# Ordering Silu and mean square on ScalarE in a quantised FFN loop, and another route for its last tile

## The chip, the cores and the metric

The kernel runs on one core of a Trainium2 chip. The metric is the device time of one execution in microseconds (us). The engines are TensorE (PE), VectorE (DVE), ScalarE (ACT), GpSimd (POOL) and the DMA queues; each executes its own instructions in the order of its program and waits on semaphores for the others.

## The reference

x is 4 x 512 tokens of 512 numbers. A first stage adds an expert FFN chosen by token id; it is not touched. The second stage, around which the change lies, adds a feed-forward block with quantised weights and activations:

```
def bitlinear158(x, w, b):
    xq = act_quant(rms_norm(x))     # per row: round(x * 127 / max|x|), 8 bits
    wq = weight_quant(w)            # -1, 0, 1 times a mean
    return xq @ wq.T + b

h = silu(bitlinear158(x, w1, b1))   # 512 -> 2048
h = gelu(h)
h = layer_norm(h, ln_g, ln_b)
x = x + bitlinear158(h, w2, b2)     # 2048 -> 512
```

## The kernel before

The 2048 tokens are 16 tiles of 128 rows (T = 16). The FFN loop goes over 8 pairs of tiles (PAIRS = 8); in pair n, A = 2n and B = 2n + 1. Each engine has its own loop over the pairs, written out by hand, and semaphores tie them together. For a tile:

- TensorE multiplies the quantised row with w1 into four PSUM banks (`ps_z`, banks 0 to 3), in two halves of 1024 columns (`first_half`, lines 1141 and 1144; the matmul of line 1144 adds the bias and closes a half). There is room for one tile, so a half waits until ScalarE has read the same half of the tile before it (`act_ok`).
- ScalarE applies Silu, one instruction for each half (`silu2`, line 554), then Gelu with the row sum (`gelu2`, line 559), then a sum of squares for the variance (`variance`, line 565). Silu and Gelu need a table load each (shown as ACT_TABLE_LOAD at their lines).
- VectorE centres and applies ln_g (`centre`, lines 922 and 925), GpSimd turns the variance into a reciprocal root (`norm3`, lines 419 and 421), VectorE scales and adds ln_b into `nrm` (`scale_shift`, line 930).
- For the second quantisation ScalarE takes the sum of squares of `nrm` (`mean_square`, line 572), GpSimd the reciprocal root (`norm4`, lines 425 and 427), VectorE the largest magnitude (`largest`, line 934), and from these the factor `qmul2` (`row_scale`, `quant_scale`, lines 939 to 946).
- GpSimd multiplies and rounds into `q2` (`quantise2`, line 431). TensorE transposes it in 16 blocks into PSUM banks 4 and 5 (`transpose_q2`, line 1155, `ps_t2`; one tile at a time, so B waits until A has been read out). VectorE moves it to SBUF (`evacuate_q2`, line 917), TensorE multiplies with w2 (`second_product`, line 1162), VectorE scales and adds the residual (`output`, line 954), GpSimd stores the rows by an indirect DMA (`store`, line 435).

The order of each engine's queue in one pair n:

- ScalarE: Silu of A, mean squares of the two tiles of the pair before, Silu of B, Gelu A and B, variance A and B. The last two mean squares stand behind the loop.
- VectorE: centre A and B, eviction of q2 of the previous B, scale_shift A, output of the previous A, scale_shift B, largest and row_scale A, output of the previous B, quant_scale A, then largest, row_scale and quant_scale of B, eviction of q2 of A.
- GpSimd: norm3 A and B, store of the previous A, norm4 A and B, store of the previous B, quantise A, quantise B.
- TensorE: first half of tile A + 4, transposes A, second half of A + 4, transposes B, second products of A and B, then both halves of tile B + 4. The first four tiles' products stand ahead of the loop; in the last two pairs there is none to add.

So ScalarE is a pair ahead of VectorE: when it applies Silu to the tiles of pair n, VectorE normalises those of pair n - 1.

Of the kernel before, what the change touches and what calls it, by code (L numbers as in the profile page):

```python
# [18 lines left out]
F16 = mybir.dt.float16  # L19
BF16 = mybir.dt.bfloat16  # L20
I32 = mybir.dt.int32
ALU = mybir.AluOpType
# [3 lines left out]
P = 128  # L26
# [5 lines left out]
T = TOKENS // P  # L32
# [5 lines left out]
MAGIC = 1.5 * 2.0 ** 23  # L38
HALF_BIAS = 1536.0
HALF_BITS = float(0x6600)  # L40
# [7 lines left out]
def build(nc, x, itok, ctx, w1, b1, ln_g, ln_b, w2, b2, out):  # L48
# [7 lines left out]
    with stack:  # L56
        def sb(name, shape, dt):
            return stack.enter_context(nc.sbuf_tensor(name, shape, dt))

        def sem(name):  # L60
            return stack.enter_context(nc.semaphore(name))
# [21 lines left out]
        def early(words):  # L83
# [34 lines left out]
        ident = sb("ident", [P, P], F16)  # L118
# [60 lines left out]
        hsum, negmu, ssq, ve3, rstd3, ssr, ve4, rms4, am2, amr2, amrec2, qmul2, a2 = (  # L179
            pair_s[:, 2 * n:2 * n + 2] for n in range(13))  # L180
# [3 lines left out]
        nrm = [stage[:, (2 + n) * F:(3 + n) * F] for n in range(2)]  # L184
# [3 lines left out]
        q2 = [w_raw[0][:, 2 * PIECE + n * F:2 * PIECE + (n + 1) * F] for n in range(2)]  # L188
        q2T = [w_raw[0][:, 2 * PIECE + 2 * F + n * F // 2:2 * PIECE + 2 * F + (n + 1) * F // 2].bitcast(F16) for n in range(2)]
# [13 lines left out]
        def odd_half(q):  # L203
            return q.bitcast(F16).rearrange("p (f a) -> p a f", a=2)[:, 0, :]

        q2_half = [odd_half(q) for q in q2]
# [4 lines left out]
        def bank(n, k=1):  # L211
            return ps[:, n * 512:(n + k) * 512]
# [12 lines left out]
        ps_cm = bank(3)[0:2, 256:256 + P]  # L225
        ps_z = bank(0, 4)
        ps_t2 = bank(4, 2).bitcast(F16)
        ps_o = [bank(6), bank(7)]

        tok_in, b1_in = sem("tok_in"), sem("b1_in")  # L230
# [23 lines left out]
        trq, q1T_ok, z_ok, act_ok = (sem(n) for n in ("trq", "q1T_ok", "z_ok", "act_ok"))  # L254
        gelu_ok, mu_ok, ssq_ok, ve3_ok, rstd3_ok = (sem(n) for n in ("gelu_ok", "mu_ok", "ssq_ok", "ve3_ok", "rstd3_ok"))
        cen_ok, nrm_ok, ssr_ok, ve4_ok, rms_ok = (sem(n) for n in ("cen_ok", "nrm_ok", "ssr_ok", "ve4_ok", "rms_ok"))
        am2_ok, amr2_ok, amrec2_ok, a2_ok, qmul2_ok = (sem(n) for n in ("am2_ok", "amr2_ok", "amrec2_ok", "a2_ok", "qmul2_ok"))
        q2_ok, tr2, q2T_ok, mmo, o_ok = (sem(n) for n in ("q2_ok", "tr2", "q2T_ok", "mmo", "o_ok"))

        CONSTS = 12  # L260
        HEAD = 8
        PAIRS = T // 2
# [19 lines left out]
        def after(eng, s, v):  # L282
            if v > 0:
                eng.wait_ge(s, v)  # L284
# [15 lines left out]
        def apart(eng, *waits):  # L300
            for w, v in waits:
                after(eng, w, v)
            eng.nop(nofuse=True)
# [30 lines left out]
        def _(pool):  # L334
# [82 lines left out]
            def norm3(t, p):  # L417
                apart(pool, (ssq_ok, t + 1))
                nc.gpsimd.tensor_scalar(ve3[:, p:p + 1], ssq[:, p:p + 1], 1.0 / F, EPS, ALU.mult, ALU.add).then_inc(ve3_ok, 1)  # L419
                pool.wait_ge(ve3_ok, t + 1)  # L420
                nc.gpsimd.tensor_tensor(rstd3[:, p:p + 1], ve3[:, p:p + 1], neghalf[:, 0:1], ALU.pow).then_inc(rstd3_ok, 1)  # L421

            def norm4(t, p):
                apart(pool, (ssr_ok, t + 1))
                nc.gpsimd.tensor_scalar(ve4[:, p:p + 1], ssr[:, p:p + 1], 1.0 / F, EPS, ALU.mult, ALU.add).then_inc(ve4_ok, 1)
                pool.wait_ge(ve4_ok, t + 1)
                nc.gpsimd.tensor_tensor(rms4[:, p:p + 1], ve4[:, p:p + 1], neghalf[:, 0:1], ALU.pow).then_inc(rms_ok, 1)

            def quantise2(t, p):
                apart(pool, (qmul2_ok, t + 1), (tr2, t - 1))  # L430
                nc.gpsimd.tensor_scalar(q2[p], nrm[p], qmul2[:, p:p + 1], MAGIC + HALF_BITS, ALU.mult, ALU.add).then_inc(q2_ok, 1)  # L431

            def store(t, p):
                pool.wait_ge(o_ok, t + 1)
                nc.gpsimd.indirect_dma_start(  # L435
                    out=out_rows, out_offset=bass.IndirectOffsetOnAxis(ap=gidx[:, t:t + 1], axis=0),
                    in_=o_sb[p], in_offset=None, bounds_check=TOKENS - 1, oob_is_err=False,
                ).then_inc(stored[p], 16)

            for n in range(PAIRS):  # L440
                A, B = 2 * n, 2 * n + 1
                norm3(A, 0)
                norm3(B, 1)
                if n:
                    store(A - 2, 0)
                norm4(A, 0)
                norm4(B, 1)
                if n:
                    store(B - 2, 1)
                quantise2(A, 0)  # L450
                quantise2(B, 1)
            store(T - 2, 0)
            store(T - 1, 1)

# [1 line left out]
        def _(act):  # L456
# [93 lines left out]
            def silu2(t, p):  # L550
                for half in range(2):
                    apart(act, (z_ok, 2 * t + half + 1), (cen_ok, t - 1), (ssq_ok, t - 1))
                    part = slice(half * F // 2, (half + 1) * F // 2)
                    nc.scalar.activation(hid[p][:, part], ps_z[:, part], ACT.Silu, scale=a1[:, t:t + 1]).then_inc(act_ok, 1)  # L554

            def gelu2(t, p):
                act.wait_ge(act_ok, 2 * t + 2)
                after(act, mu_ok, t - 1)
                nc.scalar.activation(hid[p], hid[p], ACT.Gelu, accum_out=hsum[:, p:p + 1]).then_inc(gelu_ok, 1)  # L559

            def variance(t, p):
                act.wait_ge(mu_ok, t + 1)
                after(act, ssq_ok, t)
                after(act, ssr_ok, t - p)
                nc.scalar.activation(squares, hid[p], ACT.Square, bias=negmu[:, p:p + 1],  # L565
                                     accum_out=ssq[:, p:p + 1]).then_inc(ssq_ok, 1)

            def mean_square(t, p):
                act.wait_ge(nrm_ok, t + 1)
                after(act, ssr_ok, t)  # L570
                act.wait_ge(ssq_ok, t - p + 2)
                nc.scalar.activation(squares, nrm[p], ACT.Square, accum_out=ssr[:, p:p + 1]).then_inc(ssr_ok, 1)  # L572

            for n in range(PAIRS):
                silu2(2 * n, 0)
                if n:
                    for p in range(2):
                        mean_square(2 * n - 2 + p, p)
                silu2(2 * n + 1, 1)
                for p in range(2):  # L580
                    gelu2(2 * n + p, p)
                for p in range(2):
                    variance(2 * n + p, p)
# [4 lines left out]
        def _(dve):  # L588
# [325 lines left out]
            def evacuate_q2(t, p):  # L914
                dve.wait_ge(tr2, t + 1)
                after(dve, mmo, t - 1)
                nc.vector.tensor_scalar(q2T[p], ps_t2, -HALF_BIAS, None, ALU.add).then_inc(q2T_ok, 1)  # L917

            def centre(t, p):
                dve.wait_ge(gelu_ok, t + 1)  # L920
# [20 lines left out]
            def quant_scale(t, p):  # L941
                dve.wait_ge(amr2_ok, t + 1)
                nc.vector.reciprocal(amrec2[:, p:p + 1], amr2[:, p:p + 1]).then_inc(amrec2_ok, 1)
                nc.vector.tensor_scalar(a2[:, p:p + 1], amr2[:, p:p + 1], 1.0 / 127.0, wmean[:, 1:2], ALU.mult, ALU.mult).then_inc(a2_ok, 1)
                dve.wait_ge(amrec2_ok, t + 1)
                nc.vector.tensor_scalar(qmul2[:, p:p + 1], amrec2[:, p:p + 1], 127.0, rms4[:, p:p + 1],  # L946
                                        ALU.mult, ALU.mult).then_inc(qmul2_ok, 1)
# [12 lines left out]
            for n in range(PAIRS):  # L960
                A, B = 2 * n, 2 * n + 1
                centre(A, 0)
                centre(B, 1)
                if n:
                    evacuate_q2(B - 2, 1)
                scale_shift(A, 0)
                if n:
                    output(A - 2, 0)
                scale_shift(B, 1)
                largest(A, 0)  # L970
                row_scale(A, 0)
                if n:
                    output(B - 2, 1)
                quant_scale(A, 0)
                largest(B, 1)
                row_scale(B, 1)
                quant_scale(B, 1)
                evacuate_q2(A, 0)
            evacuate_q2(T - 1, 1)
            output(T - 2, 0)  # L980
            output(T - 1, 1)

        @block.tensor
        def _(pe):
# [6 lines left out]
            for c in range(T):  # L991
                last = nc.tensor.matmul(ps_inv, one_row[:, c, :], one_tok[:, c, :], start=(c == 0), stop=(c == T - 1))
# [156 lines left out]
                    first_half(t, h)  # L1149

            def transpose_q2(t, p):
                pe.wait_ge(q2_ok, t + 1)
                after(pe, q2T_ok, t)
                for k in range(KF):
                    last = nc.tensor.transpose(ps_t2[:, k * P:(k + 1) * P], q2_half[p][:, k * P:(k + 1) * P], ident[:, :])  # L1155
                last.then_inc(tr2, 1)

            def second_product(t, p):
# [16 lines left out]
            for n in range(PAIRS):  # L1175
                A, B = 2 * n, 2 * n + 1
# [36 lines left out]
```

## Time and profile before

| | us |
|---|---|
| median of 3 runs | 398.78 |
| lowest, highest | 394.95, 399.75 |
| profiled execution | 395.99 |
| its span, first to last instruction | 394.3 |

The profiled execution is the one from which all rows come. Its times are us from the span's start; the FFN loop begins near 195 us, where the weights are ready. In a row of the timeline, the number in brackets is how long the engine stood idle just before, and what released it. A group of rows by line gives the number of instructions, their busy time, the mean of one and the idle time ahead of them.

### The profile page before, as it was taken

How to read it: one execution, taken by the hardware profiler on the slowest of the kernel's cores; microseconds unless marked ns; L12 is line 12 of the kernel's file. 1: busy time of each engine (PE TensorE's matmuls, PEld its weight loads, DVE VectorE, ACT ScalarE, POOL GpSimd, SP SyncE). 2: the span in 40 equal slices, each digit the busy share in tenths (PEclk: the TensorE clock that was granted, in tenths of full speed). 3: DMA queues.
4: the chain of work that ended last, by engine and by line, in shares of the span. 5: the costliest groups of instructions: out<-in, count | busy, mean ns of one | idle time of the engine just before them, and what ended most of it. 6: DMA issues, size and time to landing. Idle time of an engine off the chain costs nothing. (4 is left out here: it accounts for less than half of the span.)

```text
span 394.3 us, 6445 instructions
## 1 busy us (share of the span) xinstructions
PE 309.0 (78%) x1930; PEld 158.2 (40%) x1930; DVE 311.4 (79%) x537; ACT 284.8 (72%) x310; POOL 196.0 (50%) x246
## 2 busy tenths in 40 slices
PE   0339599999989888797694799898989898958273
PEld 0226265455545444454331243434344343424051
DVE  5769755689989999898625989798979797979921
ACT  3745947999967677466449999979888989985400
POOL 2470557366865742222401547646556657474622
PEclk9999989999999999899699799899989999986869
DMA  6827795100240240060560000000000101010101
GB/s 242 292 57 247 283 348 206 36 2 2 38 71 2 41 70 2 0 108 2 218 101 1 2 0 28 27 27 29 27 27 3 53 2 53 2 54 0 53 2 53
DMA packets 10064, 27.72 MB, mean 70 GB/s; under 512 B 1056, under 2 KB 1072, under 8 KB 9264
## 3 DMA queue, kind: packets, MB, share of 16 engines
q0 software_dynamic: 4672, 12.59, 13.0%
q1 hardware_dynamic: 5360, 14.72, 10.0%
q8 instruction: 18, 0.29, 0.3%
q14 instruction: 14, 0.11, 0.1%
HBM read 23.09 MB, written 4.19 MB: 69 GB/s over the span
## 5 line engine op out<-in xcount | busy, mean ns | idle before, releaser
L1141 PE MATMUL ps<-halves,q1T 128*128 128x512 f16 x256 | 65.8, 403 | 9.1 <-issue 7.2
L1162 PE MATMUL ps<-halves,stage 128*128 128x512 f16 x256 | 59.9, 391 | 2.6 <-DVE stage L917 2.6
L1041 PE MATMUL ps<-ct,hT 128*128 x228 | 57.7, 392 | 3.5 <-issue 2.0
L1041 PE MATMUL ps<-ct,gT 128*128 x228 | 53.1, 383 | 4.1 <-ACT gT L514 1.8
L435 POOL DMA_INDIRECT out_dram<-ct,gidx x16 | 26.3, 1646 | 41.1 <-DVE ct L954 33.5
L1141 PEld LDWEIGHTS ps<-halves,q1T 128*128 128x128 f16 x256 | 24.5, 103 | 44.6 <-issue 20.6
L554 ACT ACTIVATE stage<-ps,a 128x1024 f32<-128x1024 f32 x32 | 34.7, 1108 | 10.4 <-PE ps L1144 10.2
L1155 PE MATMUL ps<-ident,stage 128*128 128x128 f16 x256 | 21.4, 250 | 22.9 <-POOL stage L431 20.1
L1162 PEld LDWEIGHTS ps<-halves,stage 128*128 128x128 f16 x256 | 25.1, 101 | 34.0 <-DVE stage L917 4.9
L930 DVE SCALAR_TENSOR_TENSOR stage<-stage,pair_s,ct 128x2048 f32<-128x2048 f32 x16 | 37.5, 2344 | 1.5 <-POOL pair_s L421 1.4
L572 ACT ACTIVATE ct<-stage 128x2048 bf16<-128x2048 f32 x16 | 30.6, 1910 | 10.5 <-DVE stage L930 10.2
L925 DVE SCALAR_TENSOR_TENSOR stage<-stage,pair_s,ct 128x2048 f32<-128x2048 f32 x16 | 37.6, 2352 | 0.6
L934 DVE TENSOR_REDUCE pair_s<-stage 128x1 f32<-128x2048 f32 x16 | 36.4, 2276 | 0.0
L565 ACT ACTIVATE ct<-stage,pair_s 128x2048 bf16<-128x2048 f32 x16 | 32.0, 2000 | 4.7 <-DVE pair_s L922 4.4
L514 ACT ACTIVATE gT<-ps 128x1024 f16<-128x1024 f16 x19 | 19.3, 1016 | 20.7 <-PE ps L1005 20.4
L917 DVE TENSOR_SCALAR stage<-ps 128x2048 f16<-128x2048 f16 x16 | 19.5, 1221 | 18.1 <-PE ps L1155 18.1
L1041 PEld LDWEIGHTS ps<-ct,gT 128*128 128x128 f16 x228 | 22.2, 99 | 27.4 <-issue 6.4
L1041 PEld LDWEIGHTS ps<-ct,hT 128*128 x228 | 22.0, 100 | 27.6 <-issue 9.3
L431 POOL TENSOR_SCALAR stage<-stage,pair_s 128x2048 f32<-128x2048 f32 x16 | 31.4, 1973 | 1.3 <-DVE pair_s L946 0.9
L419 POOL TENSOR_SCALAR pair_s<-pair_s 128x1 f32<-128x1 f32 x16 | 10.6, 663 | 43.1 <-ACT ct L565 42.6
L559 ACT ACTIVATE stage<-stage 128x2048 f32<-128x2048 f32 x16 | 30.5, 1904 | 0.1
L1155 PEld LDWEIGHTS ps<-ident,stage 128*128 128x128 f16 x256 | 18.2, 114 | 29.8 <-POOL stage L431 23.6
(180 smaller groups left out, 609.3 us busy)
## 6 DMA issues: line engine op xcount, KB each, us to landing
stage<-in_L_ffn_w_dram SPq DMA_DIRECT2D x2, 4096.0 KB, 14.5
stage<-in_ctx_dram SPq DMA_DIRECT2D x4, 1024.0 KB, 8.9
x_slots<-in_L_ffn_b_dram POOLq DMA_DIRECT2D x4, 1024.0 KB, 9.6
ct<-in_L_ffn_ln_g_dram SPq DMA_DIRECT2D x1, 1024.0 KB, 4.5
ct<-in_L_ffn_ln_b_dram SPq DMA_DIRECT2D x1, 1024.0 KB, 6.6
x_slots<-in_x_dram,gidx POOLq DMA_INDIRECT x16, 3.7
out_dram<-ct,gidx POOLq DMA_INDIRECT x16, 2.8
stage<-b_s SPq DMA_DIRECT2D x6, 4.0 KB, 1.7
```

The lines of the kernel that those rows point to most:

```text
L431: nc.gpsimd.tensor_scalar(q2[p], nrm[p], qmul2[:, p:p + 1], MAGIC + HALF_BITS, ALU.mult, ALU.add).then_inc(q2_ok, 1)
L554: nc.scalar.activation(hid[p][:, part], ps_z[:, part], ACT.Silu, scale=a1[:, t:t + 1]).then_inc(act_ok, 1)
L559: nc.scalar.activation(hid[p], hid[p], ACT.Gelu, accum_out=hsum[:, p:p + 1]).then_inc(gelu_ok, 1)
L565: nc.scalar.activation(squares, hid[p], ACT.Square, bias=negmu[:, p:p + 1], accum_out=ssq[:, p:p + 1]).then_inc(ssq_ok, 1)
L572: nc.scalar.activation(squares, nrm[p], ACT.Square, accum_out=ssr[:, p:p + 1]).then_inc(ssr_ok, 1)
L925: nc.vector.scalar_tensor_tensor(nrm[p], hid[p], negmu[:, p:p + 1], g_bc, ALU.add, ALU.mult).then_inc(cen_ok, 1)
L930: nc.vector.scalar_tensor_tensor(nrm[p], nrm[p], rstd3[:, p:p + 1], b_bc, ALU.mult, ALU.add).then_inc(nrm_ok, 1)
L934: nc.vector.tensor_reduce(am2[:, p:p + 1], nrm[p], AX.X, ALU.max, apply_absolute_value=True).then_inc(am2_ok, 1)
L1041: last = nc.tensor.matmul(dst, lhsT(a * KD + k), ct[:, bass.ds(off + (b * KD + k) * D, D)], start=(n == 0 and k == 0), stop=(n == 2 and k ...
L1141: nc.tensor.matmul(ps_z[:, c], q1T[:, t * D + k * P:t * D + (k + 1) * P], w1T[:, k, c], start=(k == 0), stop=False)
L1155: last = nc.tensor.transpose(ps_t2[:, k * P:(k + 1) * P], q2_half[p][:, k * P:(k + 1) * P], ident[:, :])
L1162: last = nc.tensor.matmul(ps_o[p], q2T[p][:, k * P:(k + 1) * P], w2T[:, k, :], start=(k == 0), stop=(k == KF - 1))
```

## The change

ScalarE's queue in a pair becomes Silu A, mean square of the previous A, Silu B, mean square of the previous B. In the last pair only: GpSimd quantises A ahead of the store of the previous B, and no longer quantises B; VectorE quantises B (`quantise_last`) between its `quant_scale` and the eviction of A; TensorE transposes B into banks 0 and 1 (`ps_t2_last`), for which it waits for the new semaphore `q2_last` and for the last Silu in place of the eviction of A.

```
+        ps_t2_last = bank(0, 2).bitcast(F16)
+        q2_last = sem("q2_last")
 # GpSimd
                 norm4(B, 1)
-                if n:
+                if n == PAIRS - 1:
+                    quantise2(A, 0)
                     store(B - 2, 1)
-                quantise2(A, 0)
-                quantise2(B, 1)
+                else:
+                    if n:
+                        store(B - 2, 1)
+                    quantise2(A, 0)
+                    quantise2(B, 1)
 # ScalarE
             for n in range(PAIRS):
-                silu2(2 * n, 0)
-                if n:
-                    for p in range(2):
+                for p in range(2):
+                    silu2(2 * n + p, p)
+                    if n:
                         mean_square(2 * n - 2 + p, p)
-                silu2(2 * n + 1, 1)
 # VectorE
-                nc.vector.tensor_scalar(q2T[p], ps_t2, -HALF_BIAS, None, ALU.add)...
+                nc.vector.tensor_scalar(q2T[p], ps_t2_last if t == T - 1 else ps_t2, -HALF_BIAS, None, ALU.add)...
+            def quantise_last(t, p):
+                dve.wait_ge(qmul2_ok, t + 1)
+                after(dve, tr2, t - 1)
+                nc.vector.tensor_scalar(q2[p], nrm[p], qmul2[:, p:p + 1], MAGIC + HALF_BITS, ALU.mult, ALU.add).then_inc(q2_last, 1)
                 quant_scale(B, 1)
+                if n == PAIRS - 1:
+                    quantise_last(B, 1)
                 evacuate_q2(A, 0)
 # TensorE
             def transpose_q2(t, p):
-                pe.wait_ge(q2_ok, t + 1)
-                after(pe, q2T_ok, t)
+                if t == T - 1:
+                    pe.wait_ge(q2_last, 1)
+                    pe.wait_ge(act_ok, 2 * T)
+                else:
+                    pe.wait_ge(q2_ok, t + 1)
+                    after(pe, q2T_ok, t)
```

## Rows read from the trace of the kernel before

**Rows 1.** The page, busy time of each engine over the span.
```profile
PE 309.0 (78%) x1930; PEld 158.2 (40%) x1930; DVE 311.4 (79%) x537; ACT 284.8 (72%) x310; POOL 196.0 (50%) x246
```

**Rows 2.** The page, costliest groups: busy, mean ns, idle before, releaser.
```profile
L917 DVE TENSOR_SCALAR stage<-ps 128x2048 f16<-128x2048 f16 x16 | 19.5, 1221 | 18.1 <-PE ps L1155 18.1
```

**Rows 3.** Timeline of VectorE: start us, us, what, [idle before <-releaser].
```profile
228.55 1.23 DVE L917 TENSOR_SCALAR stage<-ps 128x2048 f16<-128x2048 f16 x1 [0.94 <-PE ps L1155]
...
234.64 1.22 DVE L917 TENSOR_SCALAR stage<-ps 128x2048 f16<-128x2048 f16 x1
...
318.87 1.22 DVE L917 TENSOR_SCALAR stage<-ps 128x2048 f16<-128x2048 f16 x1
...
333.58 1.22 DVE L917 TENSOR_SCALAR stage<-ps 128x2048 f16<-128x2048 f16 x1 [1.78 <-PE ps L1155]
...
339.62 1.22 DVE L917 TENSOR_SCALAR stage<-ps 128x2048 f16<-128x2048 f16 x1
...
361.54 1.22 DVE L917 TENSOR_SCALAR stage<-ps 128x2048 f16<-128x2048 f16 x1
```

**Rows 4.** Timeline of ScalarE, one pair, and one line of the first pair.
```profile
225.27 1.11 ACT L554 ACTIVATE stage<-ps,a 128x1024 f32<-128x1024 f32 x1 [0.35 <-PE ps L1144]
...
322.37 1.91 ACT L572 ACTIVATE ct<-stage 128x2048 bf16<-128x2048 f32 x1 [0.25 <-DVE stage L930]
...
325.30 1.91 ACT L572 ACTIVATE ct<-stage 128x2048 bf16<-128x2048 f32 x1 [0.92 <-DVE stage L930]
...
327.20 1.09 ACT L554 ACTIVATE stage<-ps,a 128x1024 f32<-128x1024 f32 x1
328.51 1.11 ACT L554 ACTIVATE stage<-ps,a 128x1024 f32<-128x1024 f32 x1 [0.21 <-PE ps L1144]
329.64 1.28 ACT L559 ACT_TABLE_LOAD   x1
```

**Rows 5.** Timeline of GpSimd in that pair.
```profile
327.46 0.19 POOL L425 TENSOR_SCALAR pair_s<-pair_s 128x1 f32<-128x1 f32 x1 [0.34 <-ACT ct L572]
327.73 0.55 POOL L427 TENSOR_TENSOR pair_s<-pair_s,neghalf 128x1 f32<-128x1 f32 x1
329.32 1.07 POOL L435 DMA_INDIRECT out_dram<-ct,gidx  x1 [1.04 <-DVE pair_s L946]
330.44 3.93 POOL L431 TENSOR_SCALAR stage<-stage,pair_s 128x2048 f32<-128x2048 f32 x2
```

**Rows 6.** Timeline of TensorE in that pair.
```profile
320.14 3.63 PE L1162 MATMUL ps<-halves,stage 128*128 128x512 f16 x16 [0.64 <-DVE stage L917]
...
325.43 0.60 PE L1144 MATMUL ps<-stage 6*128 6x512 bf16 x2
...
327.79 0.60 PE L1144 MATMUL ps<-stage 6*128 6x512 bf16 x2
...
332.47 1.07 PE L1155 MATMUL ps<-ident,stage 128*128 128x128 f16 x16 [1.65 <-POOL stage L431]
```

**Rows 7.** Windows around two groups of transposes: us, busy per engine, PEclk, DMA share, GB/s.
```profile
332.40:333.60 1.20, 1.13 (x18) 1.01 (x19) 0.02 (x1) 1.20 (x3) 1.20 (x2) 1.00 0.00 0
...
353.50:355.50 2.00, 1.89 (x16) 1.62 (x16) 0.00 (x0) 2.00 (x4) 1.96 (x2) 0.50 0.00 0
```

**Rows 8.** Timeline of TensorE, second group of rows 7, behind its gap.
```profile
353.57 1.89 PE L1155 MATMUL ps<-ident,stage 128*128 128x128 f16 x16 [4.43 <-POOL stage L431]
```

**Rows 9.** Timeline of VectorE and of TensorE behind the last pair.
```profile
371.30 0.21 DVE L946 TENSOR_SCALAR pair_s<-pair_s 128x1 f32<-128x1 f32 x1
...
374.26 0.21 DVE L946 TENSOR_SCALAR pair_s<-pair_s 128x1 f32<-128x1 f32 x1
...
378.44 1.87 PE L1155 MATMUL ps<-ident,stage 128*128 128x128 f16 x16 [1.41 <-DVE stage L917]
380.10 8.10 PE L1162 MATMUL ps<-halves,stage 128*128 128x512 f16 x32
```

**Rows 10.** Line 907 by itself: duration ns min/median/max, first and last start, forms.
```profile
L907 DVE TENSOR_SCALAR stage<-stage,winv x16: 735/742/1635, 123.0 to 183.3; 128x1024 f32<-128x1024 f32 x16
```

More of the change, by code:

```diff
@@ L916, in evacuate_q2 @@
                 after(dve, mmo, t - 1)
-                nc.vector.tensor_scalar(q2T[p], ps_t2, -HALF_BIAS, None, ALU.add).then_inc(q2T_ok, 1)
+                nc.vector.tensor_scalar(q2T[p], ps_t2_last if t == T - 1 else ps_t2, -HALF_BIAS, None, ALU.add).then_inc(q2T_ok, 1)
+            def quantise_last(t, p):
+                dve.wait_ge(qmul2_ok, t + 1)
+                after(dve, tr2, t - 1)
+                nc.vector.tensor_scalar(q2[p], nrm[p], qmul2[:, p:p + 1], MAGIC + HALF_BITS, ALU.mult, ALU.add).then_inc(q2_last, 1)
             def centre(t, p):
@@ L1151, in transpose_q2 @@
             def transpose_q2(t, p):
-                pe.wait_ge(q2_ok, t + 1)
-                after(pe, q2T_ok, t)
+                if t == T - 1:
[4 more added lines that the diff above has]
+                    after(pe, q2T_ok, t)
                 for k in range(KF):
-                    last = nc.tensor.transpose(ps_t2[:, k * P:(k + 1) * P], q2_half[p][:, k * P:(k + 1) * P], ident[:, :])
+                    last = nc.tensor.transpose((ps_t2_last if t == T - 1 else ps_t2)[:, k * P:(k + 1) * P], q2_half[p][:, k * P:(k + 1) * P], ident[:, :])
                 last.then_inc(tr2, 1)
```

## The prediction, made before the changed kernel ran

> **What bounds the kernel now.** I read the page first: no engine is busy through the span, TensorE 78%, VectorE 79%, ScalarE 72% [rows 1], so waits decide. The groups by cost came next, to see where VectorE, the busiest, stands idle in the FFN loop: nearly always ahead of line 917, the eviction of transposed q2, waiting for line 1155, the transposes, 18.1 us over the kernel [rows 2]. Then the timelines of all engines over one pair, from one eviction of a B tile (call its start E, here 318.87) to the next at 339.62 [rows 3]: a period of 20.75. The six periods from 234.64 to 361.54 take 126.90 together [rows 3], 21.15 each.
>
> One period runs like this, in us after E. VectorE does its passes over nrm and ends with qmul2 of both tiles. ScalarE computes the mean square of A at 3.50 and of B at 6.43 (322.37, 325.30), then Silu of the second tile in two halves at 8.33 and 9.64, then the table load at 10.77 [rows 4]. GpSimd takes the mean square of B into norm4 from 8.59 to 9.41 (327.46 to 327.73 + 0.55), stores at 10.45, quantises A and B from 11.57 [rows 5]. TensorE transposes A at 13.60 (332.47) [rows 6], VectorE evicts at 14.71 (333.58), and 6.04 later, behind two centrings, comes the next E [rows 3]. The ring is closed by mean square B, norm4 B, the store, quantise A, transposes A, eviction, centrings. Its slack at the mean square is small: norm4 B ends at 9.41, the store stands at 10.45.
>
> **Part 1, ScalarE's order.** Before: Silu A, squares A, squares B, Silu B. After: Silu A, squares A, Silu B, squares B. No instruction is added, but squares B now stands behind both halves of Silu B, and these wait for TensorE. That wait is already in the trace: the second half, at 328.51, sat 0.21 for line 1144 although it came last [rows 4]. TensorE cannot be sooner: the product for this Silu stands in its queue behind the second product of the B tile, which starts at 320.14 when the eviction at E is done [rows 6], and the first half's last matmuls end at 326.03, the second half's at 328.39 [rows 6]. So Silu B's halves run at about 7.28 (326.03 plus the 0.12 that the second half needed after 328.39) and at 9.64 as today. ScalarE, free after squares A at about 5.4, now idles twice in front of Silu B.
>
> Squares B starts when the second half is issued on, 1.11 after 9.64, so at 10.75 instead of 6.43: 4.32 later. What is late next:
> - Squares to norm4's start is 2.16 (325.30 to 327.46) and norm4 takes 0.82 [rows 4, 5]: done at 13.73.
> - The store of B-2 waits in GpSimd's queue behind it, ahead of quantise A. Its data is long there. The trace does not show it without such a wait. Its gap behind norm4 is 1.04, of which most is put down to VectorE [rows 5]; the lower end is 0.05, the spacing to the next instruction (330.39 to 330.44) [rows 5]. I take 0.3, nearer to the lower end because the data is ready. The store takes 1.07 and the spacing 0.05: quantise A starts at 15.15.
> - Quantise A to the transposes is 2.03 (330.44 to 332.47) [rows 5, 6]: 17.18.
> - Transposes to eviction is 1.11 at the granted clock of 1.00, the 2.4 GHz level (332.47 to 333.58) [rows 3, 6, 7]. But TensorE, which has no other work ready, now stands idle more than 5 us before them (its last queued half ended 1.65 before 332.47 [rows 6], that is at 11.95 in the period, and comes no later) instead of 1.65. Behind an idle time of 4.43 the same transposes took 1.89 instead of 1.07 [rows 8], at a granted clock of 0.50, the 1.2 GHz level [rows 7]. I take the slow one: 1.11 + 0.82 = 1.93, eviction at 19.11.
> - Plus 6.04 [rows 3]: the new period is 25.15 against 21.15.
>
> The page "TensorE: Matmul & The Clock Gate" of the Trainium skill, in its section on HAM oscillation, says that a loop with a sizeable idle gap in each iteration pays TensorE's cold start in every iteration, not once. By that all seven pairs of transposes are slow, as the 4.43 gap of [rows 8] shows for one; were they all fast, the sum below would be 5.7 lower, which is a rival.
>
> Six periods: 6 x 25.15 - 126.90 = +24.0. The first pair of the loop pays too, without a store: its second Silu half, at 225.27, waits for TensorE as well [rows 4] and stays; squares of tile 1 start at 226.38, norm4 ends 2.98 later at 229.36, quantise 0.05 behind, transposes at 231.44, eviction 1.93 later at 233.37 instead of 228.55 [rows 3]: +4.82. ScalarE's Gelu moves later by the 1.9 of the squares now ahead of it and stays hidden, since the eviction that VectorE makes before it needs Gelu moves 4.4 later. VectorE's row_scale of B waits for norm4 B too; behind it stand B's scales, which GpSimd needs only after quantise A, and the eviction, which comes later anyway. Part 1: +28.8.
>
> **Part 2, the last pair.** Here no Silu stands between the squares, so the old times hold relative to its start.
> - The store moves behind quantise A, which then waits only for qmul2 of A, at 371.51 [rows 9]; with 0.1 to start, transposes A come 2.03 later at 373.6 and end at about 375.5. The moved store is off the path: its data is ready, and only the two final stores, which wait for the last products, queue behind it.
> - The last tile's quantise on VectorE starts when its qmul2 is done, 374.47 [rows 9]. That form is not shown; line 907 does the same operations on 1024 columns in 0.742, up to 1.635 with others about [rows 10]. Two of them are 1.48 (upper end 3.27, lower end 1.47; no row points to less). I take 1.48: done at 376.03.
> - The other banks let these transposes start at once, 376.1, instead of 378.44 after the eviction [rows 9]. VectorE's eviction of A stands behind its new instruction, 376.03 to 377.2, and hides under them. From transposes to second product is 1.66 (378.44 to 380.10) [rows 9]: 377.8 instead of 380.10, -2.3. With the upper end it is -0.5. The rest follows unchanged.
>
> **The sum.** +28.8 - 2.3 = +26.5. On the profiled execution, 395.99 (a span of 394.3 and 1.7 around it), that is 422.5. The runs shown go from 394.95 to 399.75 with a median of 398.78, 2.8 above the profiled one; I add half of that, 1.4, and say 423.9.
>
> **Rivals.**
> - *The clock stays up.* If the transposes run at 2.4 GHz behind the longer gap, 7 x 0.82 = 5.7 is saved: 418.2. For it: at a gap of 1.65 they did [rows 6, 7]. Against: the gap is now over 5, and 4.43 was enough [rows 8].
> - *The cold clock reaches further.* If as much again is lost in the matmuls behind the transposes, on the way to Silu B, it costs 0.82 in six periods, +4.9: 428.8. For it: they follow directly. Against: the eviction and centrings, 6.04, run beside them and hide the first part.
> - *Not slower.* If Silu B finds its product ready, squares B is not held and only the last pair counts: 395.99 - 2.3 + 1.4 = 395.1. It decides at norm4 B: its slack to the store is 1.04 [rows 5], so the second half's product would have to be there 3.3 sooner (4.32 less 1.04) than 328.39. For it: nothing in the timeline except that squares B itself is short. Against: the 0.21 wait for TensorE in [rows 4], and TensorE's queue order, which the change leaves.
> - *Part 2 does nothing*, because VectorE's quantise is slow beside GpSimd's store, or the second product is held by something else: 2.3 more, 426.2.
>
> **How the numbers follow.** Forecast as worked out 0.62, clock stays up 0.13, cold reaches further 0.14, not slower 0.06, last pair without gain 0.05. The range: down from 423.9 by the clock (5.7), by the store's lower end (6 x 0.25 = 1.5) and by the 1.4 added, to 415; up by the store's upper end (6 x 0.74 = 4.4) and the longer cold (4.9), rounded to 432. It leaves out "not slower" and some tails, under 2 in 10. A measurement tells about 2% from no change, 8 us here: slower by more 0.92, within 0.06, faster 0.02.
>
> **What would show it.** In the changed profile squares B starts about 10.7 after the eviction of B, directly behind Silu B's second half. Idle time of ScalarE ahead of line 554 for line 1144 grows by about 3 a pair; VectorE's ahead of line 917 for line 1155 grows from about 2 to over 4 a pair, with more at line 939 for norm4. Evictions of B tiles lie about 25 apart; transposes of A take 1.89 at a clock of 0.50. Behind the last pair the second product starts 2.3 sooner relative to the last B eviction of the loop. Wrong: squares B near 6.4, a period near 21, or fast transposes behind a gap of 5.

## The result, and the profile after

| | before | after |
|---|---|---|
| median, us | 399.26 | 426.15 |
| lowest to highest | 394.95 to 402.03 | 423.1 to 428.0 |
| profiled execution | 395.99 | 423.1 |
| its span | 394.3 | 421.3 |

Four runs each. The ratio is 1.0704, 95% interval 1.0586 to 1.0823: slower. 423.9 was forecast, in a range of 415 to 432. Here and below a ratio leaves out executions more than 1.5% above the fastest of their kernel, while medians and ranges count all, so that a ratio is not always the quotient of two medians.

The page's groups by cost, of the changed kernel (its lines are 2 to 17 further down than before; line 922 is the eviction, line 560 is Silu, line 578 the mean square, lines 1154 and 1157 the first product, line 1172 the transposes, line 1179 the second product):

```profile
L560 ACT ACTIVATE stage<-ps,a 128x1024 f32<-128x1024 f32 x32 | 34.9, 1112 | 31.5 <-PE ps L1157 31.4
...
L922 DVE TENSOR_SCALAR stage<-ps 128x2048 f16<-128x2048 f16 x16 | 19.5, 1220 | 30.9 <-PE ps L1172 30.9
```

Two of the waits that grew matter most. VectorE's idle time ahead of the eviction, for the transposes, went from 18.1 [rows 2] to 30.9, and ScalarE now stands 31.4 us ahead of Silu for TensorE's product. How one leads to the other is read from one period. First the timeline of VectorE, evictions only, around the first, a middle and the last period:

```profile
232.38 1.23 DVE L922 TENSOR_SCALAR stage<-ps 128x2048 f16<-128x2048 f16 x1 [2.64 <-PE ps L1172]
...
238.42 1.22 DVE L922 TENSOR_SCALAR stage<-ps 128x2048 f16<-128x2048 f16 x1
...
314.85 1.22 DVE L922 TENSOR_SCALAR stage<-ps 128x2048 f16<-128x2048 f16 x1
...
333.75 1.22 DVE L922 TENSOR_SCALAR stage<-ps 128x2048 f16<-128x2048 f16 x1 [4.57 <-PE ps L1172]
...
339.80 1.22 DVE L922 TENSOR_SCALAR stage<-ps 128x2048 f16<-128x2048 f16 x1
...
390.88 1.22 DVE L922 TENSOR_SCALAR stage<-ps 128x2048 f16<-128x2048 f16 x1
```

The evictions of B tiles (E) at 238.42 and 390.88 enclose six periods, 152.46 in all against 126.90 [rows 3]. One by one they are 25.66, 24.92, 25.85, 24.95, 26.05 and 25.03: longer and shorter ones in turn, to which we come back. In the period from 314.85, ScalarE's timeline:

```profile
318.36 1.91 ACT L578 ACTIVATE ct<-stage 128x2048 bf16<-128x2048 f32 x1 [0.25 <-DVE stage L941]
...
322.14 1.11 ACT L560 ACTIVATE stage<-ps,a 128x1024 f32<-128x1024 f32 x1 [1.77 <-PE ps L1157]
324.50 1.11 ACT L560 ACTIVATE stage<-ps,a 128x1024 f32<-128x1024 f32 x1 [1.25 <-PE ps L1157]
325.52 1.90 ACT L578 ACTIVATE ct<-stage 128x2048 bf16<-128x2048 f32 x1
...
348.20 1.11 ACT L560 ACTIVATE stage<-ps,a 128x1024 f32<-128x1024 f32 x1 [2.89 <-PE ps L1157]
```

Mean square of A is followed by the two halves of Silu B, each with a wait for TensorE in front (1.77 and 1.25), and only then comes mean square B, at 325.52: 10.67 after E instead of 6.43 [rows 3, 4]. (The last row is the first half of Silu B in the next period, the longest.) From there the chain of waits in that window runs straight down to the transposes, for which the eviction at 333.75 waits in the rows above (start us, us, what; "x2" joins the activation and its accumulator read, and the lines left out are issue and queue entries):

```profile
325.52 2.00 ACT ct L578 x2
...
327.67 0.19 POOL pair_s L427
...
327.94 0.55 POOL pair_s L429
...
328.68 0.58 POOL out_dram L437
...
329.80 1.98 POOL stage L433
...
331.83 1.89 PE ps L1172 x16
333.72 3.41 PE ps L1154 x8
```

That is mean square B, norm4 B, the store, quantise A, transposes A, and the chain shows none of them waiting for anything but the one before it; the last row is the first product, queued behind the transposes. Last, TensorE's row of these transposes and the windows on them and on what follows them; in a window, the column behind the busy times is TensorE's granted clock:

```profile
331.83 1.89 PE L1172 MATMUL ps<-ident,stage 128*128 128x128 f16 x16 [5.08 <-POOL stage L433]
```

```profile
331.80:333.50 1.70, 1.67 (x16) 1.68 (x17) 0.00 (x0) 0.91 (x2) 1.70 (x1) 0.50 0.00 0
333.50:337.10 3.60, 3.60 (x12) 1.11 (x10) 3.31 (x3) 2.03 (x2) 0.21 (x1) 0.50 0.00 0
337.10:338.70 1.60, 1.60 (x19) 0.94 (x19) 1.56 (x3) 1.24 (x2) 1.29 (x2) 0.84 0.00 0
```

TensorE stood idle 5.08 ahead of the transposes. They and the whole next block of the first product run at 0.50, the 1.2 GHz level, before the clock is back.

Behind the last pair, VectorE's own quantise, and TensorE's timeline:

```profile
403.85 1.45 DVE L928 TENSOR_SCALAR stage<-stage,pair_s 128x2048 f32<-128x2048 f32 x1
```

```profile
403.08 1.89 PE L1172 MATMUL ps<-ident,stage 128*128 128x128 f16 x16 [5.99 <-POOL stage L433]
405.35 1.89 PE L1172 MATMUL ps<-ident,stage 128*128 128x128 f16 x16 [0.38 <-DVE stage L928]
407.03 8.19 PE L1179 MATMUL ps<-halves,stage 128*128 128x512 f16 x32
```

The new instruction takes 1.45, the transposes of the last tile start at 405.35, released by it and not by an eviction, and the second product starts 16.15 behind the last E of the loop (407.03 - 390.88) against 18.56 before (380.10 - 361.54) [rows 3, 9]: 2.41 gained.

The account of the difference between the two profiled spans, 27.0: first pair +3.78 (238.42 - 234.64 [rows 3]), six periods +25.56, last pair -2.41, and +0.07 behind it.

### The profile page after: what moved, and what is told of

The parts are those of the page before. It is cut to its first block, busy times and chain, and to the rows that moved or that the text cites. A ratio compares the mean times of both kernels' runs of the same rounds, so it can differ in the third digit from the quotient of the medians.

```text
span 421.3 us, 6445 instructions
## 1 busy us (share of the span) xinstructions
PE 317.3 (75%) x1930; PEld 163.0 (39%) x1930; DVE 312.4 (74%) x538; ACT 285.1 (68%) x310; POOL 193.2 (46%) x245
## 4 chain that ended last, share of the span: by engine, by line
PE 52%; DVE 17%; issue 13%; ACT 7%; POOL 7%; DMA 2%; DVEq 1%; POOLq 0%; SPq 0%; ACTq 0%
PE ps L1154 13%; PE ps L1054 13%; PE ps L1179 12%; PE ps L1172 5%; PE ps L1157 3%; ACT ct L578 3%; POOL stage L433 3%; DVE stage L912 3%; PE ps L1018 2%; DMA stage<-in_ctx_dram 2%; PE ps L1037 2%; DVE x_slots L848 1%; DVE halves L726 1%; DVE pair_s L945 1%; DVE stage L941 1%
## 5 line engine op out<-in xcount | busy, mean ns | idle before, releaser
L1154 PE MATMUL ps<-halves,q1T 128*128 128x512 f16 x256 | 71.1, 428 | 9.0 <-issue 7.0
L1172 PE MATMUL ps<-ident,stage 128*128 128x128 f16 x256 | 24.7, 273 | 44.4 <-POOL stage L433 42.6
L560 ACT ACTIVATE stage<-ps,a 128x1024 f32<-128x1024 f32 x32 | 34.9, 1112 | 31.5 <-PE ps L1157 31.4
L1154 PEld LDWEIGHTS ps<-halves,q1T 128*128 128x128 f16 x256 | 25.9, 108 | 47.3 <-issue 25.8
L922 DVE TENSOR_SCALAR stage<-ps 128x2048 f16<-128x2048 f16 x16 | 19.5, 1220 | 30.9 <-PE ps L1172 30.9
L1172 PEld LDWEIGHTS ps<-ident,stage 128*128 128x128 f16 x256 | 21.0, 125 | 51.6 <-POOL stage L433 46.5
L433 POOL TENSOR_SCALAR stage<-stage,pair_s 128x2048 f32<-128x2048 f32 x15 | 29.4, 1971 | 1.1 <-DVE pair_s L957 0.8
L396 POOL TENSOR_SCALAR ve<-mv 128x1 f32<-128x1 f32 x16 | 9.4, 585 | 38.5 <-DVE mv L859 38.4
```

The lines of the kernel that those rows point to most:

```text
L1154: nc.tensor.matmul(ps_z[:, c], q1T[:, t * D + k * P:t * D + (k + 1) * P], w1T[:, k, c], start=(k == 0), stop=False)
L1172: last = nc.tensor.transpose((ps_t2_last if t == T - 1 else ps_t2)[:, k * P:(k + 1) * P], q2_half[p][:, k * P:(k + 1) * P], ident[:, :])
```

## The experiments

For each run the mean period between the first and the last B eviction of the loop, E1 to E7, is read from VectorE's timeline as above; the starts of mean square B (squares B) are from ScalarE's timeline, in one of the middle periods.

| run | ScalarE's order and other edit | median, us | ratio to before (95%) | mean period | squares B after E |
|---|---|---|---|---|---|
| before | old | 399.26 | 1 | 21.15 | 6.43 |
| after | new, last pair rerouted | 426.15 | 1.070 (1.059 to 1.082) | 25.41 | 10.67 |
| e1 | new order alone | 429.64 | 1.078 (1.069 to 1.088) | 25.50 | |
| e2 | last pair alone | 394.18 | 0.991 (0.987 to 0.996) | 21.02 | |
| e3 | after, store behind quantise A | 418.05 | 1.055 (1.049 to 1.061) | 23.97 | 10.94 |
| e5 | after, TensorE's gap filled | 418.53 | 1.053 (1.044 to 1.061) | 24.26 | 10.66 |
| e6 | after, product ahead of second product | 411.80 | 1.032 (1.022 to 1.041) | 23.14 | 8.27 |
| e7 | after, squares B between Silu's halves | 403.15 | 1.011 (1.002 to 1.020) | 22.18 | 8.30 |
| e4 | old order, last pair, store behind quantise A | 387.62 | 0.978 (0.972 to 0.984) | 20.00 | |
| e9 | e4 again | 391.13 | 0.980 (0.971 to 0.988) | 20.02 | |
| e8 | e4, store behind quantise B too | 386.14 | 0.978 (0.973 to 0.984) | 19.79 | |

The kernel before, measured again beside them, had medians of 396.25 (e1 to e4), 398.41 (e5 to e7) and 396.04 (e8, e9); the ratios are to these.

**The two halves of the change.** Their edits are parts of the change's own diff: e1 takes only ScalarE's order, e2 all the rest.

> The kernel before with ScalarE's new order alone; the last pair is left as before. Theory (squares B held behind Silu B, which waits for TensorE): slower than before by the whole loss of the loop, 29 us (28.8 predicted, 29.3 read as the shift of the last eviction of a B tile in the loop), so a ratio near 1.073 and 2 to 3 us above the changed kernel. Rival (the last pair's new route costs something and hides part of the loss): the time of the kernel before plus clearly less than 27 us.

> The kernel before with the last pair's new route alone; ScalarE's order is the old one. Theory: 2.4 us faster than before (second product 2.3 to 2.4 sooner behind the last B eviction of the loop), a ratio near 0.994, the loop's periods unchanged at 20.7 to 21.9. Rival (VectorE's quantise is held up beside GpSimd's store, or the second product is held elsewhere): no gain, ratio 1.00 or more.

e1 carries the whole loss (1.078; its loop's periods are those of the changed kernel), and behind its loop the second product comes after 18.56 as before. In e2 the periods are nearly those of before, and TensorE's timeline has the second product at

```profile
376.65 7.99 PE L1180 MATMUL ps<-halves,stage 128*128 128x512 f16 x32
```

which is 16.15 behind the last E, 360.50. Both came out for the theory: the loss is the order alone, and the last pair's route is a gain on its own. The profile puts the gain at 2.41; the ratio (0.4 to 1.3% less time, 2 to 5 us) agrees. In the time of the changed kernel it was hidden by the loss of the order.

**Is it the wait for TensorE, or the order as such?** e6 moves TensorE's product ahead, e7 moves squares B into the gap between Silu's halves. Squares B stays behind a Silu of B in both.

```
# e6, TensorE
                 second_product(A, 0)
-                second_product(B, 1)
                 if n < PAIRS - 2:
                     first_product(B + 4)
+                second_product(B, 1)
# e7, ScalarE
-                for p in range(2):
-                    silu2(2 * n + p, p)
-                    if n:
-                        mean_square(2 * n - 2 + p, p)
+                silu2(2 * n, 0)
+                if n:
+                    mean_square(2 * n - 2, 0)
+                silu2(2 * n + 1, 1, (0,))      # first half
+                if n:
+                    mean_square(2 * n - 1, 1)
+                silu2(2 * n + 1, 1, (1,))      # second half
```

> The changed kernel, with TensorE's products for the Silu of tile B + 4 issued ahead of the second product of tile B instead of behind it. Theory (squares B is held because Silu B waits for these products in TensorE's queue): Silu B no longer waits, squares B starts near 8.3 behind the eviction of B, but the output of B waits for its second product, which holds VectorE: a period of about 22.6 to 23.4 and 407 to 415 in all. Rival (not the wait for TensorE but the place of Silu B ahead of squares B on ScalarE alone costs the time): squares B comes no sooner than 10 and the time stays at 424 or more.

> The changed kernel, with squares B between the two halves of Silu B. Theory: squares B starts at 8.4 behind the eviction of B, not at 10.75, so a period is 2.3 us shorter, less what the clock gives back in part: about 22.0 to 22.8, and 402 to 409 in all. The loss then goes with the start of squares B: about 2 us later than before costs a third of the loss. Rival (any Silu of B ahead of squares B costs the same, by a table load or by the order itself): 424 or more.

ScalarE's timeline of e6, behind E at 312.25:

```profile
317.67 1.09 ACT L560 ACTIVATE stage<-ps,a 128x1024 f32<-128x1024 f32 x1
319.51 1.11 ACT L560 ACTIVATE stage<-ps,a 128x1024 f32<-128x1024 f32 x1 [0.74 <-PE ps L1157]
320.52 1.90 ACT L578 ACTIVATE ct<-stage 128x2048 bf16<-128x2048 f32 x1
```

The first half has no wait left, the second 0.74, squares B starts at 8.27, and the period falls by 2.3 with the order unchanged. The price that was named beside it is there too: the output of B on VectorE waits 1.82 for its second product.

```profile
322.99 0.75 DVE L965 SCALAR_TENSOR_TENSOR ct<-ps,pair_s,x_slots 128x512 f32<-128x512 f32 x1 [1.82 <-PE ps L1179]
```

And ScalarE's timeline of e7, behind E at 306.51:

```profile
313.80 1.11 ACT L560 ACTIVATE stage<-ps,a 128x1024 f32<-128x1024 f32 x1 [1.77 <-PE ps L1160]
314.81 1.90 ACT L578 ACTIVATE ct<-stage 128x2048 bf16<-128x2048 f32 x1
...
316.70 1.10 ACT L560 ACTIVATE stage<-ps,a 128x1024 f32<-128x1024 f32 x1
```

Squares B follows the first half directly, at 8.30, and the loss drops from 7.0% to 1.1%; the mean period is still 1.0 above that of the kernel before. Both fit the theory; the rival, that any Silu of B ahead costs the same, falls. No table load stands between them in either: Silu and the square run back to back.

**Is the store part of the ring?** e3 gives every pair what the change gives the last one: quantise A, then the store.

```
# e3, GpSimd
-                if n == PAIRS - 1:
-                    quantise2(A, 0)
-                    store(B - 2, 1)
-                else:
-                    if n:
-                        store(B - 2, 1)
-                    quantise2(A, 0)
-                    quantise2(B, 1)
+                quantise2(A, 0)
+                if n:
+                    store(B - 2, 1)
+                if n < PAIRS - 1:
+                    quantise2(B, 1)
```

> The changed kernel, but in every pair GpSimd quantises A ahead of the store of the previous B (the changed kernel does so in the last pair only). Theory (the ring runs through norm4 B, store, quantise A): each of the six periods loses the store's 1.07 and its spacing, some 1.3 us, so 8 us less than the changed kernel, about 418. Rival (the store is off the ring, the loss sits between ScalarE and TensorE alone): no change, 426.

GpSimd's timeline of e3: norm4 B's last instruction, quantise A directly behind it, then the store and quantise B:

```profile
323.62 0.55 POOL L429 TENSOR_TENSOR pair_s<-pair_s,neghalf 128x1 f32<-128x1 f32 x1
324.16 1.97 POOL L433 TENSOR_SCALAR stage<-stage,pair_s 128x2048 f32<-128x2048 f32 x1
326.30 1.07 POOL L437 DMA_INDIRECT out_dram<-ct,gidx  x1 [0.17 <-issue]
327.42 1.97 POOL L433 TENSOR_SCALAR stage<-stage,pair_s 128x2048 f32<-128x2048 f32 x1
```

The period became 1.44 shorter and the median 8 lower: the store was on the ring. The ratios say 1.5% (1.070 to 1.055, with intervals that overlap), so the weight rests on the periods and on the rows.

**How much of it is the clock?** e5 fills TensorE's gap with transposes whose result is overwritten.

```
# TensorE, transpose_q2, all tiles but the last; the transposes are added for A tiles (p == 0)
+                    after(pe, q2T_ok, t)
+                    if p == 0:
+                        for k in range(64):
+                            nc.tensor.transpose(ps_t2[:, (k % KF) * P:(k % KF + 1) * P], ident[:, :], ident[:, :])
                     pe.wait_ge(q2_ok, t + 1)
-                    after(pe, q2T_ok, t)
```

> The changed kernel with 64 more transposes of the identity on TensorE in each pair, in the idle time ahead of the transposes of A, into the banks that these overwrite. Their result is not used. Theory (the clock is a smaller part of the loss): the transposes run at 1.07 instead of 1.89 and what spills from the slow clock into the product for Silu B goes, so a period falls from 25.4 to about 24.1 and the time by 7 to 8, to about 418; squares B still starts near 10.7 behind the eviction of B. Rival (the low clock is the main cause of the loss): back to within a few us of the kernel before, below 405. Third case (the added work itself stands in the way): 426 or more.

TensorE's timeline of e5, the 64 added transposes, the transposes of A behind an idle time of 1.41, and the first product; then the transposes of A in the last of the six periods:

```profile
320.99 3.75 PE L1172 MATMUL ps<-ident 128*128 128x128 f16 x64
326.14 1.07 PE L1175 MATMUL ps<-ident,stage 128*128 128x128 f16 x16 [1.41 <-POOL stage L433]
327.05 1.89 PE L1154 MATMUL ps<-halves,q1T 128*128 128x512 f16 x8
...
374.38 1.89 PE L1175 MATMUL ps<-ident,stage 128*128 128x128 f16 x16 [3.76 <-POOL stage L433]
```

The transposes take 1.07, squares B starts as late as in the changed kernel (10.66), and five of the periods are 24.1 to 24.2. In the sixth 3.76 of the gap are left, the transposes take 1.89 and the period is 24.94. So the slow clock cost the changed kernel about 1.3 in a period (25.41 against 24.1). The kernel before paid for it too, in some of its periods; of its timeline of TensorE:

```profile
290.14 1.89 PE L1155 MATMUL ps<-ident,stage 128*128 128x128 f16 x16 [1.65 <-POOL stage L431]
```

Its shortest periods are 20.75, its mean 21.15, about 0.4 more. Of the 4.26 that a period lost, then, an estimate from these periods is 0.9 for the slow clock and 3.4 (24.1 less 20.75) for the wait.

**A kernel that beats both.** With the old order the store is on the path too: quantise A could start with qmul2 of A but waits for it. e4 and e9 are the changed kernel with ScalarE's old order and with GpSimd's order of e3; e8 moves the store once more:

```
# e8, GpSimd, against e4
                 quantise2(A, 0)
+                if n < PAIRS - 1:
+                    quantise2(B, 1)
                 if n:
                     store(B - 2, 1)
-                if n < PAIRS - 1:
-                    quantise2(B, 1)
```

> ScalarE's old order, the last pair's new route, and in every pair quantise A ahead of the store of the previous B. Theory: quantise A then starts when qmul2 of A is done, near 10.1 us behind the eviction of B, not at 11.57, so the period falls from 20.75 by up to 1.5 until VectorE, which is done with its own work near 12.9, is the bound: 7 x 1.5 + 2.4 = 13 us less than before, about 383 to 388. Rival (quantise B, now behind the store, collides with VectorE's centring and comes too late for its transposes): the gain of the loop is lost and only the last pair's 2.4 stays, about 394 to 397.

> The kernel with the old order and the store behind quantise A once more, on the chip of the run beside it: ratio to the kernel before near 0.978, period 19.9, so that the difference of the two is read on one chip.

> As the kernel with the old order and the store behind quantise A, but with the store behind quantise B too. There, quantise B starts at 13.4 behind the eviction of B and its end overlaps VectorE's first centring, which takes 2.93 instead of 2.35. Theory: without the store ahead of it quantise B starts when its qmul2 is done, near 12.9, the overlap goes, and a period falls from 19.9 by about 0.5 to near 19.4: 3 us less, about 383 to 385 where the other reads 387.6. Rival (the store now falls beside the centring, takes over 2 us there and holds up norm3, or VectorE is the bound already): no gain, within 2 us of the other.

e4 and its repetition, with medians of 387.6 and 391.1, have ratios of 0.978 and 0.980. Both intervals lie below 1, so the kernel is faster; whether by a full 2% stays open, and by the medians of all executions e9 is only 1.2% below the kernel before beside it. The period repeats: 20.00 and 20.02. Rows of e4's timeline from the end of one period, on GpSimd and VectorE:

```profile
303.83 1.97 POOL L433 TENSOR_SCALAR stage<-stage,pair_s 128x2048 f32<-128x2048 f32 x1 [0.76 <-DVE pair_s L955]
...
305.97 1.07 POOL L437 DMA_INDIRECT out_dram<-ct,gidx  x1 [0.17 <-issue]
...
306.96 1.23 DVE L920 TENSOR_SCALAR stage<-ps 128x2048 f16<-128x2048 f16 x1 [0.37 <-PE ps L1170]
307.09 1.97 POOL L433 TENSOR_SCALAR stage<-stage,pair_s 128x2048 f32<-128x2048 f32 x1
...
308.28 2.93 DVE L934 SCALAR_TENSOR_TENSOR stage<-stage,pair_s,ct 128x2048 f32<-128x2048 f32 x1
```

Quantise A starts at 10.17 behind E (293.66) and VectorE waits 0.37 for its transposes, so VectorE is nearly the bound. The rival of e4 is seen in a small part: quantise B (307.09) is under way when the centring starts, which takes 2.93 instead of 2.35. e8 takes the store from ahead of quantise B: the mean period shrinks by 0.2, less than the 0.5 expected, the median of 386.14 misses the 383 to 385, and the centring still takes 2.61 in most periods. The medians favour e8 over e9 by 5 us, but the ratios, 0.978 and 0.980 with intervals that overlap, don't separate the two.

## Why the prediction was right, and where it missed

- **Silu B's halves wait and hold squares B.** Foretold at 7.28 and 9.64 behind E with squares B at 10.75; read at 7.29, 9.65 and 10.67 in the period shown, one of the shorter ones. e6 and e7 moved it by its cause, and the period followed.
- **The ring: norm4 B, store, quantise A, transposes, eviction.** Each step stands in the chain of waits. The store's unknown start was taken as 0.3 behind norm4; it is 0.19. e3 took the store out, and a period became 1.44 shorter, where the store, the 0.19 and the spacing make 1.31.
- **The clock.** Transposes A were put at 1.89 in all pairs behind a gap of over 5. The gaps are 5.06 to 5.14 in the second to sixth pairs and 7.43 in the seventh, and the transposes take 1.89 there; in the first pair, behind 3.76, they took 1.27. The section "HAM oscillation" of the page "TensorE: Matmul & The Clock Gate" of the Trainium skill says that a loop with a gap in each iteration pays the cold start in each. The trace agrees: each of the seven pairs had a slow stretch, the first one mostly in the product behind its transposes (3.41 for 8 matmuls, against 1.89). What the prediction said for its rival, that the clock stayed up behind a gap of 1.65, was true of the rows that it showed only: at 290.14 of the same trace, above, a gap of 1.65 was followed by 1.89 too, so the length of the gap alone did not decide.
- **The period was mis-sized, 25.15 against a mean of 25.41.** The step that fell short ends at the transposes: the slow clock reaches into the first product behind them, and in three of the six periods far enough to delay Silu B (by up to 1.1: the first half then waited 2.89 instead of 1.77). Those are the periods of 25.66 to 26.05; the others, of 24.92 to 25.03, are 0.1 to 0.2 under the forecast; of the 0.20 in the period shown, 0.11 are the store's start and 0.08 squares B, which followed Silu sooner than was taken. The forecast had this longer reach of the slow clock as a rival of its own, with 0.82 in every period; it came in half of them. e5 has no such long period where the gap was filled and the clock was up, so the lengthening goes with the slow clock.
- **First pair.** +4.82 was foretold, +3.78 measured; of the difference of 1.04, 0.62 are the faster transposes, 1.27 instead of 1.89, and 0.2 the earlier start of the loop (198.50 against 198.70 for the first Silu), ahead of anything that the change touches; the rest is spread over small steps. That this pair's clock was faster was luck: in e1, with the same order, the granted clock was 0.50 from 218 to 230 and the A eviction came 2.0 later (234.39 against 232.38).
- **Last pair.** -2.3 foretold, -2.41 measured in the changed kernel and in e2; VectorE's quantise took 1.45 where 1.48 was taken. (The 376.03 of the working holds 0.08 that it does not name: 374.47 and 1.48 make 375.95.)
- **The sum.** +26.5 foretold on the profiled execution, +27.0 measured. The errors of the period (+1.6) and of the first pair (-1.0) partly cancel, which is luck. The range's upper terms add up to 433.2, not 432; the result lies inside either. The median after, 426.15, lies 2.3 above the 423.9 given: the profiled execution was the fastest of four.
- **Signs.** Idle time ahead of line 917 (now 922) was to grow to over 4 a pair; it is 4.6 in the loop. That ahead of Silu was to grow by about 3 a pair and grew from 10.2 to 31.4, 21 over seven pairs. Idle time ahead of line 939 (now 950) grew as foretold, from 1.7 in all to 15.0, of which 14.0 for norm4.

## What to carry to other kernels

An engine that executes in order takes on the wait of every instruction that is moved ahead: before interleaving two streams, ask what each instruction waits for and when that lands, not only how long it takes. A small store ahead of the instruction that everybody waits for cost about its whole length in every iteration here (1.44 a period in e3, 1.0 in e4 against e2), and less behind it, where nothing on the ring waited for it. A wait added to a ring also lengthens the idle time of the engines in it, and on TensorE this showed a second time, as a slower clock (0.50 behind the gaps of 5 us).

## What the runs showed that was not expected

The clock came back at very different times behind equal gaps. e4 and e9 are the same kernel, and in both TensorE stands idle 7 us in the loop's first pair (to 218.21 and 220.18). Windows on what follows, e4 first:

```profile
217.50:222.00 4.50, 3.79 (x11) 1.24 (x12) 3.79 (x3) 4.42 (x5) 1.62 (x4) 0.63 0.00 0
222.00:226.00 4.00, 4.00 (x18) 1.40 (x16) 3.86 (x6) 3.67 (x5) 2.67 (x3) 1.00 0.02 4
```

```profile
220.20:224.20 4.00, 4.00 (x10) 1.10 (x10) 3.71 (x2) 3.92 (x4) 0.99 (x3) 0.50 0.00 0
224.20:229.00 4.80, 4.80 (x12) 1.16 (x10) 4.27 (x10) 1.86 (x3) 2.78 (x4) 0.50 0.01 3
229.00:232.60 3.60, 3.60 (x9) 1.03 (x8) 0.00 (x0) 3.25 (x3) 1.90 (x1) 0.51 0.00 0
232.60:236.00 3.40, 3.40 (x28) 1.81 (x28) 1.72 (x3) 3.40 (x5) 0.00 (x0) 1.00 0.00 0
```

In e4 the clock is back at 1.00 from 222, some 4 us after the first matmul. In e9 it stays at 0.50 for some 12 us of back-to-back matmuls, and the first eviction of the loop waits 5.49 for its transposes instead of 0.91. That alone is 4.6 us between two executions of one kernel, more than the last pair's route is worth; differences of this size are better read from periods inside one profile than from medians.
